# A mixture-of-experts kernel: block products and output groups in turn, another order of VectorE's steps, splits taken out of the search, and token sums by tile

### Which function is being tuned?

```python
logits = xf @ router_w + router_b
scores = softmax(logits, axis=-1)
G, idx = top_k(scores.T, K)             # E=8 experts, K=1024 tokens each
toks = xf[idx]
h1 = relu(einsum('ekh,ehf->ekf', toks, w1) + b1[:, None, :])   # 512 -> 2048
eo = einsum('ekf,efh->ekh', h1, w2) + b2[:, None, :]           # 2048 -> 512
contrib = (eo * G[..., None]).reshape(-1, h)
y = zeros_like(xf).at[idx.reshape(-1)].add(contrib)
```

### Which lines change?

TensorE: the products come in another order (`S1*T1` before `S2*T2`), and each is followed by one group. Product 1 waits for the last sum but one of the pair before, product 2 for the last. VectorE: two splits come first in a step, the first two sums wait together, and the last sum comes before the third "hi" copy. ScalarE: up to two splits before the copy of the first product. The eighth down weights are loaded and split last (step 6), not in step 0. In the search two splits are left instead of seven; the others come after the lists, or behind the token splits. For expert 0 the first gathers' buffers are swapped, GpSimd's second weight sums come after the gathers, and two sums of token blocks are taken by tile of 128 tokens.

```diff
+        FIRST_SPLITS = ((0, 0), (0, 1), (0, 2), (1, 0), (2, 0), (2, 1))
+        FIRST_SEQUENCE = ([("up", 0), ("down", 0), ("up", 1)] +
-        FIRST_SEQUENCE = ([("up", 0), ("up", 1), ("down", 0)] +
...
-        SEQUENCE = [("up", 0), ("up", 1)] + [("down", j) for j in range(PAIRS)] + [("up", j) for j in range(2, PAIRS)]
+        SEQUENCE = ([("up", 0), ("up", 1)] + [("down", j) for j in range(PAIRS - 1)] +
+                    [("up", j) for j in range(2, PAIRS)] + [("down", PAIRS - 1)])
-        USED = {**{s: (10 + s,) for s in range(PAIRS - 2)}, 0: (9, 10)}
+        USED = {s: (9 + s,) for s in range(PAIRS - 1)}
-        PRODUCTS = ("11*11", "S2*T2", "S1*T1", "12*21", "S3*T3", "S4*22", "22*T4")
+        PRODUCTS = ("11*11", "S1*T1", "S2*T2", "12*21", "S3*T3", "S4*22", "22*T4")
-        MIXED = (0, 1, 2, "g0", "g1", 3, "g2", 4, "g3", "g4", 5, "g5", 6, "g6", "g7")
+        MIXED = (0, "g0", 1, "g1", 2, "g2", 3, "g3", 4, "g4", 5, "g5", 6, "g6", "g7")
...
+            weight_sums(0, 0)
             pool.wait_ge(scores_ready, 1)
...
-            weight_sums(0, 0)
-            weight_sums(0, 1)
             pool.wait_ge(idx_ready, 1)
             for q in range(TILES):
-                pool.indirect_dma_start((yb, gath)[q // TT][:, q % TT, :], None, xn2_d[:, :],
+                pool.indirect_dma_start((gath, yb)[q // TT][:, q % TT, :], None, xn2_d[:, :],
...
+            weight_sums(0, 1)
             expert(0, False)
...
                     if unit:
-                        product_out(*unit)
                         for owner, n, part in downs:
                             weights_high(owner, n, part)
+                        for owner, n, part in islice(ups, 2 - len(downs)):
+                            weights_high(owner, n, part)
+                        product_out(*unit)
...
-                            for owner, n, part in islice(ups, 2 if k == 0 else 1):
+                            for owner, n, part in islice(ups, 1):
...
-                    for weights, part in islice(first_low, int(done + n >= ROUNDS - 7)):
+                    for weights, part in islice(first_low, int(done + n >= ROUNDS - 2)):
                         weights_low(0, weights, part)
...
-                    dve.wait_ge(up_done, products + 2)
+                    dve.wait_ge(up_done, products + 3)
                     done = dve.tensor_tensor(both[:, :], pa[:, 1], first[:, :], ALU.add)
                 elif k == 1:
                     dve.wait_ge(sums_done, sums + 1)
-                    dve.wait_ge(up_done, products + 3)
...
+            for weights, part in FIRST_SPLITS[2:]:
+                weights_low(0, weights, part)
             tokens_low(0, 0)
             tokens_low(0, 1)
-            dve.wait_ge(tok_out, TILES)
-            dve.tensor_tensor(t1, b12, b11, ALU.subtract).then_inc(t_sums, 1)
-            dve.wait_ge(t_sums, 1)
-            dve.tensor_tensor(t2, b22, t1, ALU.subtract).then_inc(t_sums, 1)
...
+            for q in range(TT):
+                columns = slice(q * P, (q + 1) * P)
+                b11, b21, b12, b22 = (xf[:, tb, 2 * z:2 * z + 2, columns] for tb in range(2) for z in range(2))
+                t1, t2 = (sums_of_tokens[:, k, :, columns] for k in range(2))
+                dve.wait_ge(tok_out, TT + q + 1)
+                order.mark(dve.tensor_tensor(t1, b12, b11, ALU.subtract))
+                order.settled()
+                done = dve.tensor_tensor(t2, b22, t1, ALU.subtract)
...
             def unit_work(e, j, others, middle, result):
+                others(2)
                 product_sum(e, j, 0)
                 product_sum(e, j, 1)
-                others(2)
                 middle()
...
                 hidden_low(e, j, 1)
+                product_sum(e, j, 6)
                 hidden_high(e, j, 2)
-                product_sum(e, j, 6)
...
-                if k == 1:
-                    past(pe, sums_done, number * SUMS_OF_PAIR)
+                if k in (1, 2):
+                    past(pe, sums_done, number * SUMS_OF_PAIR + k - 2)
```

More of the change, by code:

```diff
@@ L1694, in _ @@
                 scan_weights(act, keep, 2 * SCANS - 2 + k, scan[:, k, :])
-            for n in range(3):
-                for part in range(parts_of(FIRST_SEQUENCE[n][0])):
-                    weights_high(0, n, part)
+            for n, part in FIRST_SPLITS:
+                weights_high(0, n, part)
             for q in range(TILES):
@@ L1704, in _ @@
                 tokens_high(0, b)
+            weights_high(0, 2, 2)
             product_out(0, 0)
@@ L1826, in per_token @@
                 return v.unsqueeze(1).broadcast_to([P, NT, E])
-            scale_steps, first_low = iter(range(10)), iter([(n, part) for n in range(3) for part in range(parts_of(FIRST_SEQUENCE[n][0]))])
+            scale_steps, first_low = iter(range(10)), iter(FIRST_SPLITS[:2])
             side = search(high, SHIFTS[0], 0, 0)
@@ L1993, in _ @@
             lists(0)
+            for weights, part in FIRST_SPLITS[2:]:
+                weights_low(0, weights, part)
             tokens_low(0, 0)
             tokens_low(0, 1)
-            b11, b21, b12, b22 = (xf[:, tb, 2 * z:2 * z + 2, :] for tb in range(2) for z in range(2))
-            t1, t2 = sums_of_tokens[:, 0], sums_of_tokens[:, 1]
-            dve.wait_ge(tok_out, TILES)
-            dve.tensor_tensor(t1, b12, b11, ALU.subtract).then_inc(t_sums, 1)
-            dve.wait_ge(t_sums, 1)
-            dve.tensor_tensor(t2, b22, t1, ALU.subtract).then_inc(t_sums, 1)
+            for q in range(TT):
[6 more added lines that the diff above has]
+                done = dve.tensor_tensor(t2, b22, t1, ALU.subtract)
+                if q < TT - 1:
+                    order.mark(done)
+            done.then_inc(t_sums, 2)
+            b12, b22 = xf[:, 1, 0:2, :], xf[:, 1, 2:4, :]
+            dve.tensor_tensor(b12, b22, b12, ALU.subtract).then_inc(t_sums, 1)
             tokens_low(0, 2)
-            dve.tensor_tensor(b12, b22, b12, ALU.subtract).then_inc(t_sums, 1)
             tokens_low(0, 3)
+            b11, b21, t2 = xf[:, 0, 0:2, :], xf[:, 0, 2:4, :], sums_of_tokens[:, 1]
             dve.wait_ge(t_sums, 2)
@@ L2009, in _ @@
                 tokens_low(0, b)
+            weights_low(0, 2, 2)
             def unit_work(e, j, others, middle, result):
+                others(2)
                 product_sum(e, j, 0)
                 product_sum(e, j, 1)
-                others(2)
                 middle()
@@ L2149, in transposed @@
                 if is_zero(e):
-                    tile = (yb, gath)[q // TT][:, q % TT, :]
+                    tile = (gath, yb)[q // TT][:, q % TT, :]
                     pe.wait_ge(s_first[q], 16)
```

### What did one profiled run look like?

The page is one execution under the profiler, slowest core; times in us unless marked ns, Lnnn a source line. Parts: engine busy times, 40 slices in busy tenths (PEclk is TensorE's granted clock), DMA queues, the critical chain, the costliest instruction groups (busy, mean ns, idle before and its releaser), DMA issues.

```text
span 1936.6 us, 29441 instructions
## 1 busy us (share of the span) xinstructions
PE 1717.7 (89%) x9898; PEld 829.3 (43%) x9898; DVE 1437.0 (74%) x2395; ACT 969.6 (50%) x1480; POOL 759.1 (39%) x675
## 2 busy tenths in 40 slices
PE   7678888887438999999999999999999999999997
PEld 4244444443223444444444444444444444444443
DVE  4687777744669887888788688777877878786860
ACT  2276666666114653564464455456435545653330
POOL 2166666663221333443243344334433433453211
PEclk8769999998658999999999999999999999999999
DMA  4334444333322634643462464346155444525002
GB/s 158 81 96 121 121 121 121 100 132 131 110 62 75 217 109 120 169 152 93 94 189 77 115 170 147 98 102 197 57 124 162 145 98 120 180 48 137 17 8 36
DMA packets 126067, 223.34 MB, mean 115 GB/s; under 512 B 16554, under 2 KB 61994, under 8 KB 125918
## 3 DMA queue, kind: packets, MB, share of 16 engines
q1 hardware_dynamic: 111582, 187.82, 31.1%
q0 software_dynamic: 14336, 33.56, 9.4%
HBM read 174.00 MB, written 33.55 MB: 107 GB/s over the span
## 4 chain that ended last, share of the span: by engine, by line
PE 47%; DVE 13%; issue 9%; ACT 3%; POOL 1%; DVEq 0%; DMA 0%; ACTq 0%; POOLq 0%
PE p_results L2196 9%; PE p_results L2197 9%; PE p_results L2198 9%; PE p_products L2178 7%; PE p_products L2181 6%; PE p_products L2180 6%; DVE hidden_hi L1961 4%; DVE hidden_lo L1967 2%; ACT weights_scanned L128 2%; PE p_tokens_T L2158 1%; DVE hidden L1945 1%; DVE hidden L1950 1%; DVE hidden L1934 1%; DVE first_and_sixth L1941 1%; DVE up_blocks_lo L1741 1%
## 5 line engine op out<-in xcount | busy, mean ns | idle before, releaser
L1621 ACT ACTIVATE hidden<-hidden,b_scaled,relu_scale 128x512 f32<-128x512 f32 x256 | 206.9, 810 | 445.7 <-DVE hidden L1934 290.3
L2196 PE MATMUL p_results<-down_weights_hi,hidden_hi 128*128 128x512 f16 x1024 | 388.4, 379 | 0.0
L2197 PE MATMUL p_results<-down_weights_lo,hidden_hi 128*128 128x512 f16 x1024 | 388.2, 379 | 0.0
L2198 PE MATMUL p_results<-down_weights_hi,hidden_lo 128*128 128x512 f16 x1024 | 388.1, 379 | 0.0
L2178 PE MATMUL p_products<-token_blocks_hi,up_blocks_hi 128*128 128x512 f16 x896 | 343.4, 383 | 41.9 <-DVE hidden L1950 28.5
L2180 PE MATMUL p_products<-token_blocks_lo,up_blocks_hi 128*128 128x512 f16 x896 | 342.5, 382 | 0.0
L2181 PE MATMUL p_products<-token_blocks_hi,up_blocks_lo 128*128 128x512 f16 x896 | 342.5, 382 | 0.0
L465 POOL TENSOR_TENSOR probs<-exps,probs 128x512 f16<-128x512 f32 x160 | 188.9, 1185 | 139.5 <-ACT probs L508 137.8
L1967 DVE TENSOR_TENSOR hidden_lo<-hidden,hidden_hi 128x512 f16<-128x512 f32 x256 | 207.7, 811 | 6.1
L1518 POOL TENSOR_TENSOR up_weight_sums<-weights_raw 128x256 f32<-128x256 f32 x64 | 57.7, 901 | 360.4 <-DVE up_blocks_lo L1741 246.4
L1500 POOL DMA_INDIRECT out_rows<-results,index_scatter x64 | 116.0, 1812 | 196.3 <-ACT results L1652 180.6
(11 more groups left out here) (317 smaller groups left out, 3168.0 us busy)
## 6 DMA issues: line engine op xcount, KB each, us to landing
weights_raw<-in_w SPq DMA_DIRECT2D x128, 512.0 KB, 5.1
weights_scanned<-in_w SPq DMA_DIRECT2D x118, 512.0 KB, 4.2
x_in<-in_x SPq DMA_DIRECT2D x8, 1024.0 KB, 5.4
x_rows<-in_x SPq DMA_DIRECT2D x8, 1024.0 KB, 6.0
q_stack<-q_hi SPq DMA_DIRECT2D x64, 128.0 KB, 3.4
out_rows<-x_rows SPq DMA_DIRECT2D x8, 1024.0 KB, 4.2
normed_rows<-x_normed SPq DMA_DIRECT2D x8, 1024.0 KB, 4.4
q_stack<-q_lo SPq DMA_DIRECT2D x32, 128.0 KB, 3.3
```

Source lines behind the costliest of these rows:

```text
L1621: act.activation(hid[:, k, :], hid[:, k, :], ACT.Relu, scale=relu_scale[:, bass.ds(e, 1)], bias=b1s[:, bass.ds(e * FC + chunk, 1)]).then_i ...
L2196: pe.matmul(py[:, t, :], high[:, tok], w2h[:, at, :], start=begin, stop=False)
L2197: pe.matmul(py[:, t, :], high[:, tok], w2l[:, at, :], start=False, stop=False)
L2198: done = pe.matmul(py[:, t, :], low[:, tok], w2h[:, at, :], start=False, stop=end)
```

### How fast was the old version?

| | us |
|---|---|
| median of 3 runs (1936.53 to 1937.94) | 1936.67 |
| the profiled execution: its time, its span | 1938.36, 1936.6 |
| busy: PE, DVE, ACT, POOL | 1717.7, 1437.0, 969.6, 759.1 |
| 498 to 564 us (search and lists): PE, DVE busy, granted clock | 16.99, 53.47, 0.53 |
| 564 to 590 us (gather, first tokens): PE, DVE busy, granted clock | 14.78, 13.53, 0.57 |
| 590 to 737 us (mostly expert 0): PE, DVE busy, granted clock | 137.07, 127.86, 0.99 |
| 905 to 1073 us (one expert's length): PE, DVE busy, granted clock | 162.75, 132.24, 0.99 |

### Faster or slower?

Run time went down by 0.71%.

| | us | ratio to before (95% interval) |
|---|---|---|
| before, 4 runs | 1936.60 | |
| the change, 4 runs (1920.92 to 1924.02) | 1922.76 | 0.9929 (0.9912 to 0.9947) |

The change is faster by 14 us, a third of the 41 us that were forecast, and outside the range of 1880 to 1918. The profiled execution took 1922.72 us with a span of 1921.0, so 15.6 us less than the span of before.

A forecast was written before the change was run, and what follows sets the result against it. It took TensorE (PE) to bound the expert part, now and then held up by VectorE. 26 us of waits, 10 of slow matmuls and 5 before expert 0 made 41 us, to 1896 us, range 1880 to 1918.

The forecast's parts named there:

- Most of the 32 us of waits go.: Expert part: most of TensorE's 32 us of waits, 25.4 of them for the last sum of the pair before, would go.
- 26 us less waiting: Expert part: the share of the forecast gain of 41 us put down to TensorE's waits going.
- It ends slower if the later first sums leave VectorE too little room, so that the seventh product waits for the fifth sum.: Expert part, slower case: 0.7 us lost in each of 64 pairs, nothing gained, 1981 us; chance of slower 0.07.
- The eighth down split leaves the crowded first step.: An expert's first step: the change takes the eighth down split off this crowded step; no separate size given.
- 10 of the 13 us of slow matmuls come back.: Expert part: some 10 of 13 us of slow matmuls after stalls go, estimated at 1.7 us in each of eight experts.
- 5 us ahead of expert 0.: Before expert 0: 3 us from moving splits out of the search plus about 2 us from shorter token sums.
- The term of 3 us for the splits taken out of the search: Before expert 0: moving four splits over 1.2 us into the idle 10.8 us before the tokens gives an estimated 3 us.
- The term of 2 us for the token sums: Before expert 0: two token sums, 1.23 and 1.22 us behind the last tile, shrink to a quarter, giving about 2 us.
- The split that now stands before the first sums costs nothing.: A step's start: the split is free, as the first sum waits 5.1 us for three products and two groups anyway.

### Why was the prediction wrong?

**Main cause.** The change holds parts that work against each other. The new order on VectorE and ScalarE (two weight splits ahead of a step's first sums, the last sum one place earlier) and the new start of expert 0 are worth 20 and 10 us: put into the kernel before alone, they took 1916.5 and 1926.1 us beside 1936.5. The new order on TensorE, a group of the second product behind each block product, costs 17 us: the changed kernel with TensorE's old order took 1905.6 us, against 1922.8 with the new one. These 17 us are TensorE's new wait for ScalarE's copies of token tiles: with that wait taken away by another order of two steps on ScalarE, the changed kernel took 1905.5 us. The forecast of 1896 us had it the other way round: it counted on TensorE's order for most of the gain. TensorE's new order alone in the kernel before was not run.

**"Most of the 32 us of waits go."** This is the step that failed. The wait that was looked at did go: TensorE's waits for the last sum of the pair before (25.4 us from 620 us on, 27.7 from 600) fell to 0.4; VectorE's and ScalarE's new order alone brings the 27.7 to 13.7. What TensorE's new order would displace in the rest of the step was not followed through, and two waits took its place, 31.1 us together. The sum counted on 26 us less waiting; TensorE's waits from 600 us on fell from 35.5 to 34.1 us.

- *Token copies, 16.5 us.* The bank of a transposed token tile is copied out by ScalarE behind the ReLU that the fourth product leads to. In the old order the first transposition had three products ahead of it and the fourth right behind it. In the new one it has two ahead. Counted from the first transposition, the fourth product now ends a product and a group later (1.29 + 0.65 = 1.94 us), while the place of the next transposition comes only one product later (1.29 us). The 0.65 us of difference is what a wait grew by: from 0.24 us to 0.89, three times in an expert. That this wait is on the path was shown by taking it away: with ScalarE's copy put ahead of a weight scan of 1.23 us, the changed kernel took 1905.5 us, 17 us less, and the waits for the copies came to 0.3 us in all.
- *First sum, 14.6 us.* The fifth product overwrites the bank that the first sum reads. In the old order two products and three groups lay between the two (4.5 us), in the new one a product and two groups (2.6 us). When VectorE is late, the new order has little room. It is late in the first step of experts 2 to 5, where it stands twice (1.74 and 2.12 us in expert 4) behind the jump back to the head of its loop, and in the seventh step of every expert that has tokens to prepare, right behind the stretch in which GpSimd's token sums hold three of its instructions up by 5.3 us (expert 4). That the one or the other makes the sum late is read from the rows and was not tried.

**"It ends slower if the later first sums leave VectorE too little room, so that the seventh product waits for the fifth sum."** The right kind of risk was named, with the wrong product: it was the fifth that waited, for the first sum, in 11 pairs and not in 64 (the seventh waited for the fifth sum twice, 1.9 us). The forecast followed a step in which nothing else runs; those that lose are the first step behind the jump of VectorE's loop, the steps with tile copies and the step behind GpSimd's token sums.

**"The eighth down split leaves the crowded first step."** Taken as a gain. With TensorE's new order it is a loss: with that split put back, the kernel took 1916.7 us, 6 us less. The first step was not made long by the split alone: in the kernel before, VectorE stood idle there for 2.28 and 1.48 us in expert 2, behind the jump of its loop. With the longer split put back in front it stood once, not twice, and the waits for the first sum fell from 14.6 to 9.9 us; why is open. Beside TensorE's old order the rows point the other way: those waits are 7.0 us with that split in the first step and 1.5 us with it in the seventh, in two kernels that also differ in the start of expert 0.

**"10 of the 13 us of slow matmuls come back."** Mis-sized. One stall with a half-clock stretch behind it was taken for all eight experts. The records of the kernel before show three such stretches of 3.4 us in the expert part, an estimated 5.1 us lost, of which the change gave back 3.4.

**"5 us ahead of expert 0."** The term of 3 us for the splits taken out of the search was about right: the lists are ready 4.1 us earlier. The term of 2 us for the token sums did not show: from the lists to the first sum the changed kernel takes 0.9 us longer, so the lead there is 3.2 us. That this part alone gave 10 us was not foreseen; the other 6 lie in three later experts, in whose first step VectorE stands idle once in place of twice, for a reason that is open. The total of 10 is thus no support for the 5.

**"The split that now stands before the first sums costs nothing."** Right in ordinary steps, where VectorE waits up to 2.7 us for the third product in spite of the split. Taken over all steps the new place is a gain that the sum put at nothing: with the splits put back behind those sums TensorE's 14.6 us of waits for the first sum were gone, but the waits for the token copies grew from 16.5 to 28.0 us, and the kernel took 1931.2 us, 8 us more.

### What carries over to other kernels?

When a bank or buffer is wanted at another time, list every hand-over of that step, not the one whose wait is being removed: for each, the distance on the bound engine between the instruction that releases and the one that needs, before and after. Here a reordering that shortened two other distances, by 0.65 and 1.9 us, cost more than the wait that it removed. And a change of several parts deserves a run of each part: this one left 17 us behind, which the swap of two steps on ScalarE, or TensorE's old order, gives back. And before a standing engine is put down to its neighbour's work, look for a place where that work runs and the engine does not stand.

### What did the runs show of the hardware?

GpSimd's work on SBUF holds VectorE up, by the operands. VectorE's and GpSimd's timelines of the changed kernel, during the sums of the next expert's tokens:

```profile
1355.38 2.17 DVE L1964 CAST hidden_hi<-hidden 128x512 f16<-128x512 f32 x1
1357.59 2.71 DVE L1970 TENSOR_TENSOR hidden_lo<-hidden,hidden_hi 128x512 f16<-128x512 f32 x1
1360.23 0.68 DVE L1953 TENSOR_TENSOR hidden<-p_products,first_and_sixth 128x512 f32<-128x512 f32 x1
1360.83 1.98 DVE L1964 CAST hidden_hi<-hidden 128x512 f16<-128x512 f32 x1
1362.84 0.69 DVE L1970 TENSOR_TENSOR hidden_lo<-hidden,hidden_hi 128x512 f16<-128x512 f32 x1
1363.45 0.42 DVE L1964 CAST hidden_hi<-hidden 128x512 f16<-128x512 f32 x1
```

```profile
1354.91 2.36 POOL L1533 TENSOR_TENSOR gathered<-tokens_T 128x1024 f32<-128x1024 f32 x1 [12.81 <-ACT tokens_T L1630]
1357.35 2.41 POOL L1536 TENSOR_TENSOR gathered<-tokens_T,gathered 128x1024 f32<-128x1024 f32 x1
1359.72 2.80 POOL L1538 TENSOR_TENSOR tokens_T<-tokens_T 128x1024 f32<-128x1024 f32 x1
```

The copy of 0.42 us takes 2.17 and 1.98, the subtraction of 0.69 us takes 2.71, and each ends 0.3 to 0.5 us after the instruction of GpSimd's that it met; the sum with one operand in PSUM takes its usual 0.68 in the middle of one. The Trainium skill, "GPSIMD Engine Reference", section "8. Key points", says that GpSimd shares its SBUF interfaces with VectorE, with contention for VectorE's instructions in a two-port mode or with two SBUF inputs. The trace agrees for the subtraction, which has two SBUF inputs (2.71 us), and for the sum with one operand in PSUM (0.68 us); whether the copy runs in a two-port mode no row tells.

The first instruction of VectorE behind a jump back to the head of its loop stood late. In the changed kernel VectorE stood 1.73 to 2.01 us there in experts 2 to 5, and a second time for 2.12 to 2.49 us, even ahead of a sum with one operand in PSUM; in expert 1 (the loop's first pass) and in expert 6 (behind the loop) it did not stand, with the same scatters of 1.54 us under way. The other kernels' traces show the same experts. The profile names no releaser for most of it. The records have a packet of the DMA queue for instructions (q14) between 1267.50 and 1267.75 us and another between 1271.00 and 1271.25, near the start of the two standings of expert 4. With TensorE's old order the second packet came too (1259.25 to 1259.50) and VectorE did not stand a second time. So loading of VectorE's program may be the cause, the scatters alone are not; which engine those packets serve is not recorded, every such jump falls among scatters, and neither was tried by itself.

The same stall of TensorE, 2.15 us in the kernel before, was followed by 3.4 us at half clock in two experts (granted clock 0.50 from 955.4 and from 1460.6 us), and in two others by none (granted clock 1.00 from 1119 to 1127 and from 1287 to 1295 us around a stall of 2.15 and 2.16 us).
